# Matmul order inside an output block: all W_hi products, then all W_lo products, in place of alternating pairs

## What was changed

The W_hi and the W_lo matmul of one product become two helpers. In the loop over steps, each block issues its W_hi matmuls for all k and then its W_lo matmuls for all k. In blocks 0 and 1, which are filled as carry tiles arrive, the grouping is inside the stretches between the waits. The first two steps keep the pairs. Number, shapes and operands of the matmuls are unchanged, and so are the waits.

```diff
-            def product(parity, m, k):
-
-                out_cols = slice(m * P, (m + 1) * P)
-                pe.matmul(bank[m][:, 0:2 * COLS], w_hi[:, k, out_cols],
+            def high(parity, m, k):
+
+                pe.matmul(bank[m][:, 0:2 * COLS], w_hi[:, k, m * P:(m + 1) * P],
                           carry[:, parity, k, :, :].rearrange("p s c -> p (s c)"), start=(k == 0), stop=False)
-                last = pe.matmul(bank[m][:, 0:COLS], w_lo[:, k, out_cols], carry[:, parity, k, 0, :],
+
+            def low(parity, m, k):
+
+                last = pe.matmul(bank[m][:, 0:COLS], w_lo[:, k, m * P:(m + 1) * P], carry[:, parity, k, 0, :],
                                  start=False, stop=(k == K - 1))
                 if k == K - 1:
                     last.then_inc(psum_ready, 1)
 
+            def product(parity, m, k):
+
+                high(parity, m, k)
+                low(parity, m, k)
...
                     pe.wait_ge(carry_ready, done + K - 2)
                     for k in range(K - 2):
-                        product(parity, 0, k)
+                        high(parity, 0, k)
+                    for k in range(K - 2):
+                        low(parity, 0, k)
                     pe.wait_ge(carry_ready, done + K - 1)
-                    product(parity, 0, K - 2)
+                    high(parity, 0, K - 2)
                     for k in range(K - 1):
-                        product(parity, 1, k)
+                        high(parity, 1, k)
+                    low(parity, 0, K - 2)
+                    for k in range(K - 1):
+                        low(parity, 1, k)
                     pe.wait_ge(carry_ready, done + K)
-                    product(parity, 0, K - 1)
-                    product(parity, 1, K - 1)
+                    for m in range(2):
+                        high(parity, m, K - 1)
+                    for m in range(2):
+                        low(parity, m, K - 1)
                     for m in range(2, K):
                         for k in range(K):
-                            product(parity, m, k)
+                            high(parity, m, k)
+                        for k in range(K):
+                            low(parity, m, k)
```

## What the kernel has to compute

```python
x = x + conv(group_norm(x), W, b)

def conv(fea, W, b):                       # fea: (4, 1024, 48, 48), W: 1024 x 1024 (one tap)
    def step(carry, x):
        new = relu(einsum('oc,ncw->now', W, carry) + b) + x
        return (new, new)
    xs = moveaxis(fea, 2, 0)               # 48 rows of 1024 x (4*48)
    _, ys = scan(step, xs[0], xs[1:])      # down
    down = concatenate([xs[:1], ys])
    _, ys2 = scan(step, down[-1], down[:-1], reverse=True)   # up
    return moveaxis(concatenate([ys2, down[-1:]]), 0, 2)
```

## Where the time went without the edit

| | |
|---|---|
| time, median of 3 runs | 1852.2 us (1851.82 to 1853.01) |
| profiled execution: time, span | 1852.03 us, 1850.2 us |
| granted TensorE clock, mean | 0.999 |
| PE / PEld busy | 1716.7 us (93%) / 1715.8 us (93%), 12036 instructions each |
| DVE / POOL / ACT busy | 65% / 35% / 17% |
| chain that ended last | PE 91% (the W_hi line L411 63%, the W_lo line L413 28%), DMA 4%, DVE 4% |

### One profiled run, no edit

The page is one execution under the profiler, slowest core; times in us unless marked ns, Lnnn a source line. Parts: engine busy times, 40 slices in busy tenths (PEclk is TensorE's granted clock), DMA queues, the critical chain, the costliest instruction groups (busy, mean ns, idle before and its releaser), DMA issues.

```text
span 1850.2 us, 33139 instructions
## 1 busy us (share of the span) xinstructions
PE 1716.7 (93%) x12036; PEld 1715.8 (93%) x12036; DVE 1197.5 (65%) x3282; ACT 315.9 (17%) x763; POOL 646.4 (35%) x1145
## 2 busy tenths in 40 slices
PE   0029999999999999999999999999999999999999
PEld 0029999999999999999999999999999999999999
DVE  7998666667666666666665666556565656666564
ACT  0011111111111111111111111111111111111111
POOL 0046444445444444444432222222222222222222
PEclk9999999999999999999999999999999999999999
DMA  9953222121212222220002242424333333424111
GB/s 351 368 189 120 92 79 102 69 103 68 102 68 103 74 96 86 85 96 24 0 0 76 111 153 102 153 102 154 114 141 123 133 134 122 147 108 153 51 51 51
DMA packets 61436, 206.07 MB, mean 111 GB/s; under 512 B 4160, under 2 KB 33856, under 8 KB 61376
## 3 DMA queue, kind: packets, MB, share of 16 engines
q1 hardware_dynamic: 61232, 205.54, 30.8%
q10 hardware_dynamic: 144, 0.00, 0.0%
HBM read 136.32 MB, written 69.21 MB: 111 GB/s over the span
## 4 chain that ended last, share of the span: by engine, by line
PE 91%; DMA 4%; DVE 4%; SPq 1%; issue 0%; POOL 0%; ACT 0%; POOLq 0%; DVEq 0%
PE bank L411 63%; PE bank L413 28%; DMA x_ring<-x_rows 2%; DMA d_ring<-x_rows 2%; SPq L142 1%; DVE work L286 1%; DVE d_ring L342 1%; DVE moments L297 0%; DVE carry L332 0%; DVE carry L334 0%; DVE d_ring L365 0%; DVE w_lo L349 0%; DVE summed L360 0%; DVE spread L311 0%; POOL xn L226 0%
## 5 line engine op out<-in xcount | busy, mean ns | idle before, releaser
L411 PE MATMUL bank<-carry,w_hi 128*128 128x384 f32 x6016 | 1715.2, 360 | 14.0 <-DVE carry L334 10.5
L413 PE MATMUL bank<-carry,w_lo 128*128 128x192 f32 x6016 | 1507.5, 251 | 0.0
L413 PEld LDWEIGHTS bank<-carry,w_lo 128*128 128x128 f32 x6016 | 1151.1, 191 | 0.0
L411 PEld LDWEIGHTS bank<-carry,w_hi 128*128 128x128 f32 x6016 | 1133.0, 188 | 14.6 <-issue 9.9
L360 DVE TENSOR_TENSOR summed<-bank,work 128x192 f32<-128x192 f32 x752 | 266.9, 355 | 552.9 <-ACT work L273 528.9
L273 ACT ACTIVATE work<-bank,bias_sb 128x192 f32<-128x192 f32 x752 | 306.4, 420 | 1417.5 <-PE bank L413 1417.5
L243 POOL TENSOR_TENSOR x_ring<-x_ring,d_ring 128x192 f32<-128x192 f32 x384 | 229.1, 596 | 662.4 <-DVE carry L334 649.6
L334 DVE TENSOR_TENSOR carry<-d_ring,carry 128x192 fp32r<-128x192 f32 x752 | 337.7, 449 | 26.1
L223 POOL TENSOR_TENSOR xn<-x_ring,gn_mean 128x192 f32<-128x192 f32 x376 | 215.1, 572 | 396.5 <-DVE d_ring L365 387.5
L332 DVE CAST carry<-d_ring 128x192 fp32r<-128x192 f32 x752 | 197.2, 262 | 26.1
L226 POOL TENSOR_TENSOR xn<-xn,gn_rstd 128x192 f32<-128x192 f32 x376 | 191.4, 509 | 29.5
(11 more groups left out here) (24 smaller groups left out, 12.2 us busy)
## 6 DMA issues: line engine op xcount, KB each, us to landing
x_ring<-x_rows SPq DMA_DIRECT2D x88, 768.0 KB, 6.8
out_rows<-x_ring SPq DMA_DIRECT2D x47, 768.0 KB, 3.9
down_rows<-d_ring SPq DMA_DIRECT2D x40, 768.0 KB, 3.6
d_ring<-down_rows SPq DMA_DIRECT2D x40, 768.0 KB, 5.7
d_ring<-x_rows SPq DMA_DIRECT2D x12, 1536.0 KB, 16.2
x_ring<-x_rows SPq DMA_DIRECT2D x8, 1536.0 KB, 16.4
d_ring<-w_t SPq DMA_DIRECT2D x7, 512.0 KB, 9.0
out_rows<-x_ring SPq DMA_DIRECT2D x8, 96.0 KB, 1.6
```

The lines of the kernel that those rows point to most:

```text
L411: pe.matmul(bank[m][:, 0:2 * COLS], w_hi[:, k, out_cols], carry[:, parity, k, :, :].rearrange("p s c -> p (s c)"), start=(k == 0), stop=False)
L413: last = pe.matmul(bank[m][:, 0:COLS], w_lo[:, k, out_cols], carry[:, parity, k, 0, :], start=False, stop=(k == K - 1))
```

## A guess before measuring

The prediction took TensorE's pace to bound the kernel where the change acts. Intervals removed, added and moved summed to 0, so it forecast 1852 us, range 1835 to 1885 us.

## On the chip

Run time went up by 0.77%.

The changed kernel took 1866.55 us (median of 8 runs, 1866.05 to 1866.91) against 1852.31 us for the kernel before in the same session: 1.0077 times, 95% interval 1.0065 to 1.0088. It is slower by 14.2 us. Of the ten runs of the kernel with groups of two, further down, eight took 1864.8 to 1865.7 us and two 1845.3 and 1846.5 us, less than the kernel before, so its interval is wide; what sets the two apart was not traced.

A forecast was written before the change was run, and what follows sets the result against it.

The forecast's parts named there:

- what bounds the kernel: From 500 to 1000 us TensorE is busy all 500.00 us, 0.284 us for a pair of W_hi and W_lo products.
- the step boundary: At the row boundary TensorE waited for a carry only twice, 10.5 us in all; that slack should stay.
- one load at a time, hidden under the matmul ahead: One spare set of weights: the long W_hi matmul covers the next load, the short W_lo one perhaps not quite.
- the intervals as constants: Grouped, W_hi runs go at about 0.18 us each and W_lo runs at 0.11 us each, as in pairs.
- the sum of 0: Removed, added and moved: the same 6016 intervals of each kind in another order, so no change in time.
- within 0.2%: Outcome of practically no change against the kernel before, given chance 0.59.
- the way to slower: The 0.02 us until a load starts shows in 5060 W_lo following W_lo: 101 us, giving 1953 us; slower had chance 0.25.
- 1953 and 1751 us: Times if each W_lo following a W_lo pays 0.02 us, and if W_hi runs go at 0.16 us; slower 0.25, faster 0.16.

## Looking back

### Why the prediction was right and wrong

**The main cause.** Grouping lines up W_lo matmuls of 192 columns, which are too short to cover a weight load of 128 columns. Inside such a run the loads start 111 to 112 ns apart; in alternating pairs a load under a W_lo matmul took 108 ns. Seven such intervals in a block of sixteen matmuls cost about 3 ns each, 22 ns together, the W_hi run gives about 5 ns back, and a block went from 2276 to 2293 ns, a step of the recurrence from 18.204 to 18.360 us. Over 92 steps that is 14.4 us; 14.2 us were measured (1852.31 to 1866.55 us). With W_lo matmuls made as wide as W_hi ones, the two orders took 2221.67 and 2221.38 us: once each matmul covers a load, the two orders differ by 0.3 us, no more than the runs of one of them do. With half as many weight columns in seven of eight W_lo loads, the grouped kernel took 1757.31 us (one run) and the intervals between those loads fell to 85 to 91 ns: the load, not the matmul or the supply of instructions, sets the pace of a W_lo run.

**Where in a block the loss sits.** That depends on what one compares with. The W_hi intervals settle at 173 ns, but the first three after a W_lo run took 180, 176 and 182 ns, 18 ns more together, which is as much as the whole block lost. With the products in groups of two (two W_hi, two W_lo and so on) a block also took 2293 ns: fewer W_lo matmuls followed a W_lo, but the W_hi intervals took 179 and 174 ns and never settled at 173. So the loss is neither a fixed price for each W_lo that follows a W_lo nor one for each change from W_lo to W_hi. What is shown is its condition: matmuls that are too short to cover the next load.

**Right: what bounds the kernel, and the step boundary.** The prediction read TensorE's pace as the bound and said that the waits for the carry would stay as short as they were. TensorE waited twice for a carry, 10.0 us in all, against 10.5 before, and was busy for all of the 500 us looked at.

**Right: one load at a time, hidden under the matmul ahead.** The prediction read from load starts that the W_hi matmul covers the next load and the W_lo matmul perhaps does not. The kernels with half as many weight columns (85 to 91 ns from load to load) and with wide W_lo matmuls (173 ns for every load) bear this out. It also held that it plays no part which weights come next: in groups of two a load of the same matrix as the one before took 108 ns and a load of the other matrix 112, so a repeat of the matrix is not what slows a load. The Trainium skill, "TensorE: Matmul & The Clock Gate", section "LDWEIGHTS (loading the stationary operand)", puts a load at its columns divided by 1.2 in ns; the estimate from it for 128 columns is 106.7 ns. The traces come near it, with 108 ns from one load's start to the next under a W_lo matmul in pairs and 111 to 112 ns in a W_lo run.

**Wrong: the intervals as constants.** The step that failed is the sum of 0 for intervals removed, added and moved, which took the interval under a W_lo matmul (0.11 us) and the one under a W_hi matmul (0.18 us) as two fixed prices that only change places. They depend on their neighbours: 108 ns became 111 to 112, 176 ns became 173 after three slower ones (180, 176 and 182). No row before showed a run of equals, and the timeline's hundredths of a microsecond could not show a shift of 3 ns; but 3 ns in 5060 places, the W_lo matmuls that now follow a W_lo, are 15 us, 0.8% of the time. The forecast "within 0.2%" allowed 3.7 us, so the sum had to hold to less than 1 ns for each such place. The forecast of no change was thus held with more confidence than the rows could carry.

**Wrong in size: the way to slower.** The named rival was that the 20 to 30 ns from the start of a matmul to the start of the next load, hidden before, also show in each W_lo that follows a W_lo. The intervals under such matmuls did grow, but it priced 5060 of them at 20 ns each, 101 us. In the trace after, the next load does start 19 to 25 ns after the recorded start of such a W_lo matmul, against 2 to 4 ns in pairs, but from load to load the interval grew by only about 3 ns: those 20 ns lie inside the interval and are not added to it. The measured time of 1866.55 us lay inside the range of 1835 to 1885 us, but by luck, since neither of the two times worked out for a change, 1953 and 1751 us, lies there.

**Open.** Why a load in a W_lo run takes 3 to 4 ns more than one in an alternating pair, and why the first three W_hi intervals after a run are slow, no run here shows. No run shortened the loads in the alternating order either. The first load under a run of W_lo took 108 ns in the trace and only the later ones 111 to 112. That would fit a small cost where a load is started by a matmul that was itself held up for its weights. It is only argued: in the kernel with half loads a full load at the end of the run took 111 ns, though the matmul ahead had run at the short pace.

### What to carry to other kernels

Where TensorE alternates between matmuls longer and shorter than a weight load, keep them alternating: here runs of eight were 0.77% slower. Here the loads set the time of the short ones: with half the columns in seven of eight W_lo loads the grouped kernel took 5.9% less, though it then leaves out part of the product. More columns for the short matmuls removed the price of the order, but the kernel took 2221 us. What order moved here is a few ns per matmul. Before forecasting "no change" from equal counts of intervals, multiply the smallest step that the trace's rounding hides by the number of places: here 3 ns in 5060 places make 15 us, as much as the whole result.

### What the runs showed of the hardware that was not expected

A covered matmul of 384 columns started every 173 ns at a granted clock of 1.00, in either order; in alternating pairs with narrow W_lo it took 176 ns. So in the kernel before, the W_hi interval also was 3 ns longer than a covered one, beside the 20 ns by which the interval of a full load under a W_lo matmul (108 ns) exceeds that of a load with half the columns (about 88 ns). That the 3 ns come from a W_hi matmul held up for its weights is argued, not shown.

The first three W_hi intervals behind a run of uncovered loads took 180, 176 and 182 ns before they settled at 173. So a run of short matmuls also showed in the long ones behind it.
